# Block tables spread by one matmul, shorter routing arithmetic and new stage orders in a linear-attention and mixture-of-experts kernel

**Profile.** The page is one execution under the profiler, slowest core; times in us unless marked ns, Lnnn a source line. Parts: engine busy times, 40 slices in busy tenths (PEclk is TensorE's granted clock), DMA queues, the critical chain, the costliest instruction groups (busy, mean ns, idle before and its releaser), DMA issues.

```text
span 703.6 us, 15257 instructions
## 1 busy us (share of the span) xinstructions
PE 562.6 (80%) x4689; PEld 433.0 (62%) x4689; DVE 490.3 (70%) x1618; ACT 335.5 (48%) x704; POOL 283.6 (40%) x297
## 2 busy tenths in 40 slices
PE   0558898897988979879884499978989699998840
PEld 0336675665765657656662377856768588887630
DVE  2656989988899888898879735655664233334897
ACT  1436565374563745638441166534445355554420
POOL 3000000170440704407053276377777365655550
PEclk9969999898998999989887589999999999999985
DMA  5960705071160621707293355566666455569997
GB/s 152 294 90 2 90 20 73 10 175 35 66 152 10 158 51 57 161 1 174 44 336 149 95 148 160 136 180 183 202 192 192 134 171 172 160 202 406 407 397 251
DMA packets 63518, 107.10 MB, mean 152 GB/s; under 512 B 10320, under 2 KB 42448, under 8 KB 63440
## 3 DMA queue, kind: packets, MB, share of 16 engines
q1 hardware_dynamic: 42640, 62.23, 33.4%
q0 software_dynamic: 13056, 36.46, 15.5%
q10 hardware_dynamic: 7744, 7.44, 3.1%
HBM read 48.48 MB, written 45.02 MB: 133 GB/s over the span
## 4 chain that ended last, share of the span: by engine, by line
PE 43%; DVE 22%; issue 10%; ACT 10%; DMA 8%; POOL 5%; SPq 2%; ACTq 0%; DVEq 0%; POOLq 0%
PE gate_up L1551 11%; PE misc L1070 5%; PE y L1568 5%; PE misc L1163 3%; DMA front_parts<-rows_by_expert 3%; PE misc L1531 3%; DVE sc_lo L760 3%; PE num L1144 3%; POOL expert_results L1393 3%; DMA expert_results<-q_stack,target 3%; ACT token_rows L602 2%; PE misc L1181 2%; PE misc L1081 2%; ACT front_parts L544 2%; PE scores L1104 2%
## 5 line engine op out<-in xcount | busy, mean ns | idle before, releaser
L492 POOL DMA_INDIRECT rows_by_expert<-token_rows,row_index x128 | 128.4, 1003 | 298.2 <-DVE token_rows L906 261.6
L1393 POOL DMA_INDIRECT expert_results<-q_stack,target x144 | 144.1, 1001 | 87.5 <-ACT q_stack L1415 54.4
L1551 PE MATMUL gate_up<-we,bT 128*128 x576 | 152.7, 389 | 1.9 <-DVE act L1476 0.8
L1551 PEld LDWEIGHTS gate_up<-we,bT 128*128 128x128 f32 x576 | 105.1, 195 | 17.3 <-issue 6.2
L760 DVE SCALAR_TENSOR_TENSOR sc_lo<-scores,sc_hi 128x512 f16<-128x512 f32 x128 | 81.8, 682 | 14.9 <-ACT sc_hi L581 14.6
L581 ACT ACTIVATE sc_hi<-scores 128x512 f16<-128x512 f32 x128 | 69.1, 595 | 38.1 <-PE scores L1111 37.8
L1568 PE MATMUL y<-we,actT 128*128 x288 | 75.7, 385 | 11.5 <-DVE actT L1483 6.2
L1415 ACT ACTIVATE q_stack<-y,weight_target 128x256 f32<-128x256 f32 x144 | 60.4, 470 | 44.2 <-DMA expert_results<-q_stack,target 24.7
L1476 DVE TENSOR_TENSOR act<-silu,gate_up 128x256 f32<-128x256 f32 x72 | 30.3, 421 | 71.4 <-ACT silu L1407 71.4
L1401 ACT ACTIVATE bT<-misc 128x512 f32<-128x512 f32 x72 | 42.9, 597 | 74.6 <-PE misc L1531 70.7
L1568 PEld LDWEIGHTS y<-we,actT 128*128 128x128 f32 x288 | 53.5, 191 | 24.4 <-issue 17.3
(11 more groups left out here) (230 smaller groups left out, 1112.1 us busy)
## 6 DMA issues: line engine op xcount, KB each, us to landing
front_parts<-rows_by_expert SPq DMA_DIRECT2D x144, 134.0 KB
results<-expert_results SPq DMA_DIRECT2D x16, 1024.0 KB, 10.3
we<-wexp SPq DMA_DIRECT2D x16, 384.0 KB, 9.6
x_all<-x SPq DMA_DIRECT2D x8, 512.0 KB, 9.3
q_stack<-qT_hi SPq DMA_DIRECT2D x32, 128.0 KB
k_stack<-kT_hi SPq DMA_DIRECT2D x32, 128.0 KB
out<-x_all ACTq DMA_DIRECT2D x16, 256.0 KB, 7.0
expert_results<-q_stack,target POOLq DMA_INDIRECT x144
```

Of the source, the lines that this page charges most:

```text
L492: pool.indirect_dma_start(out=xg[:, :], out_offset=bass.IndirectOffsetOnAxis(ap=idx[:, f % 2, j * TOPK + k:j * TOPK + k + 1], axis=0), in_ ...
L1393: pool.indirect_dma_start(out=y4[:, :], out_offset=bass.IndirectOffsetOnAxis(ap=ids[n % NEXT][:, h, :], axis=0), in_=yb[n % NYB][:, h, :], ...
L1551: i = pe.matmul(out, xT[n % NXT][:, k, h * P:(h + 1) * P], w, start=(k == 0), stop=(k == KD - 1))
```

**Old kernel.**

| | before |
|---|---|
| median of 3 runs | 707.73 us (705.73 to 709.41) |
| profiled execution | 705.44 us, span 703.6 us |
| granted TensorE clock, mean | 0.911 |
| TensorE busy (share of the span) | 562.6 us (80%) |
| VectorE busy | 490.3 us (70%) |
| ScalarE busy | 335.5 us (48%) |
| GpSimd busy | 283.6 us (40%) |

**Task.**

```python
def block(x):
    x = x + attention(layernorm(x))
    return x + experts(layernorm(x))

def attention(x):                      # causal linear attention, chunks of 128
    q, k, v = (heads(x @ W.T) for W in (Wq, Wk, Wv))
    q, k = elu(q) + 1, elu(k) + 1
    for qb, kb, vb in chunks(q, k, v):
        scores = (qb @ kb.T) * tril
        out = (qb @ S + scores @ vb) / (qb @ z + scores.sum(-1)) + 1e-12
        S, z = S + kb.T @ vb, z + kb.sum(0)
    return out @ Wo.T

def experts(x):
    scores = sigmoid(x @ gate.T)                       # 16 experts
    choice = scores + e_bias
    group = top2(choice.reshape(T, 4, 4)).sum(-1)      # keep the 2 best of 4 groups
    idx = top_k(where(in_kept_group, choice, 0), 4)    # 4 experts a token
    w = scores[idx] / (scores[idx].sum() + 1e-20)
    return sum_k w[k] * (silu(x @ gate_proj[idx[k]].T) * (x @ up_proj[idx[k]].T)) @ down_proj[idx[k]].T
```

**Change tried.**

- Block tables: each block now sits on a partition of its own. A comparison of the experts' block counts with the partition number, with two sums, gives the block's row step and expert as one number each on its partition. These numbers are multiplied onto diagonals (the identity, and a table of base-16 digits), and one matmul with ones (`tw0`, on TensorE) spreads them to all partitions; `tables` reads the result from PSUM. Both tables go this way; the twelve stages `ge0` to `ge11` are gone, and the class ends are computed in `tb0`.
- Group comparison: one subtraction and one comparison with a tiny negative or zero threshold instead of four operations. Mask of the kept groups, keys and the two reciprocal roots: one operation fewer each.
- Constants for this are made by GpSimd (13 instead of 11 pieces) and VectorE at the start; `router0` goes from the front to the first tile.
- The stage orders of TensorE, ScalarE and VectorE change in every kind of tile.

```diff
-        "last": ["sc1", "nm0", "aT3p", "pr3p", "aT0", "sc2", "nm1", "gT0p", "pr0", "gR0p", "sc3", "gB0p", "aT1", "nm2", "pr1",
-                 "gC0p", "aT2", "nm3", "pr2", "aT3", "pr3"],
+        "last": ["aT3p", "sc1", "nm0", "pr3p", "aT0", "nm1", "sc2", "gT0p", "pr0", "gR0p", "sc3", "gB0p", "aT1", "tw0", "nm2",
+                 "pr1", "gC0p", "nm3", "aT2", "pr2", "aT3", "pr3"],
...
-        "both": ["xTs", "sl1", "su1", "qe0", "at0", "po3p", "ss0", "qe1", "qs0", "qs1", "gN0p", "ke0", "sl2", "ke1", "lnS2",
-                 "ks0", "ks1", "po0", "ss1", "su2", "at1", "vs0", "r0p", "sl3", "r1p", "ss2", "vs1", "su3", "at2", "r2p", "r3p",
-                 "po1", "r4p", "kts0", "lnN2", "r5p", "kts1", "sl0n", "r6p", "r7p", "ss3", "r8p", "at3", "po2", "su0n", "r9p"],
+        "both": ["xTs", "sl1", "su1", "qe0", "at0", "po3p", "qe1", "ss0", "qs0", "gN0p", "qs1", "lnS2", "ke0", "sl2", "ke1",
+                 "at1", "ss1", "ks0", "po0", "ks1", "su2", "r0p", "vs0", "r1p", "sl3", "ss2", "vs1", "r2p", "r3p", "su3", "at2",
+                 "po1", "lnN2", "r4p", "kts0", "r5p", "kts1", "r6p", "sl0n", "r7p", "r8p", "ss3", "at3", "po2", "su0n", "r9p"],
...
-        "last": ["sl1", "su1", "at0", "ss0", "po3p", "cnt0", "gN0p", "sl2", "su2", "ss1", "at1", "fst0", "po0", "fst1", "sl3",
-                 "fst2", "r0p", "su3", "r1p", "fst3", "fst4", "po1", "r2p", "fst5", "ss2", "r3p", "at2", "r4p", "r5p", "r6p",
-                 "r7p", "r8p", "r9p", "ss3", "at3", "po2", "po3", "done0"],
+        "last": ["sl1", "ss0", "su1", "at0", "po3p", "cnt0", "gN0p", "fst0", "ss1", "fst1", "sl2", "fst2", "po0", "at1", "su2",
+                 "sl3", "r0p", "r1p", "r2p", "fst3", "r3p", "r4p", "r5p", "at2", "r6p", "ss2", "r7p", "r8p", "r9p", "po1",
+                 "su3", "at3", "po2", "ss3", "po3", "done0"],
...
         def gN(phase, t, f, n, name):
             dve.wait_ge(s_rs2, 2 * f + 2)
-            chain(dve.tensor_tensor(nw[:, 2, :], nw[:, 1, :], nw[:, 1, :], ALU.mult))
+            chain(dve.scalar_tensor_tensor(nw[:, 2, :], nw[:, 1, :], -0.5, nw[:, 1, :], ALU.mult, ALU.mult))
             chain(dve.scalar_tensor_tensor(nw[:, 2, :], mvs[:, :, 1], LN_EPS, nw[:, 2, :], ALU.add, ALU.mult))
-            chain(dve.tensor_scalar(nw[:, 2, :], nw[:, 2, :], -0.5, 1.5, ALU.mult, ALU.add))
...
-            dve.tensor_tensor(cmp_[0][:, :, :, :], new, old, ALU.is_gt)
-            chain(dve.tensor_tensor(cmp_[1][:, :, :, :], new, old, ALU.is_equal))
-            chain(dve.tensor_tensor(cmp_[1][:, :, :, :], cmp_[1][:, :, :, :], lower, ALU.mult))
-            chain(dve.tensor_tensor(cmp_[0][:, :, :, :], cmp_[0][:, :, :, :], cmp_[1][:, :, :, :], ALU.add))
+
+            chain(dve.tensor_tensor(cmp_[:, :, :, :], new, old, ALU.subtract))
+            chain(dve.tensor_tensor(cmp_[:, :, :, :], cmp_[:, :, :, :], lower, ALU.is_gt))
...
+        def on_partitions(passed, step, expert, b):
+
+
+            n = passed.shape[1]
+            at_ = seg_scratch[:, 0:2 * n].rearrange("p (a e) -> p a e", a=2)
+            dve.scalar_tensor_tensor(at_[:, 0, :], passed, pcol, step, ALU.is_le, ALU.mult)
+            chain(dve.scalar_tensor_tensor(at_[:, 1, :], passed, pcol, expert, ALU.is_le, ALU.mult))
+            chain(dve.tensor_reduce(place[:, 0:2], at_, AX.X, ALU.add))
+            chain(dve.tensor_scalar(place[:, 0:1], place[:, 0:1], row_p, 1.0 / P, ALU.add, ALU.mult))
+            dve.tensor_scalar(diagonal[:, 0:b], ident[:, 0:b], place[:, 0:1], None, ALU.mult)
+            dve.tensor_scalar(diagonal[:, P:P + 2 * NB // PACK], digits[:, 0:2 * NB // PACK], place[:, 1:2], None, ALU.mult).then_inc(s_tw, 1)
+
+        def tables(bank, u, b, first):
+
+            dve.wait_ge(s_mr[bank], u + 1)
+            n, w = b.stop - b.start, slice(b.start // PACK, b.stop // PACK)
+            high = P + NB // PACK
+            d = b_m[bank]
+            dve.tensor_scalar(row_table[:, b], d[:, 0:n], float(P), first, ALU.mult, ALU.add)
+            chain(dve.tensor_scalar(rowid[:, b], d[:, 0:n], float(P), first, ALU.mult, ALU.add))
+            dve.tensor_scalar(rowid[:, b], rowid[:, b], pcol, None, ALU.add)
+            chain(dve.tensor_scalar(wordf[:, w], d[:, high:high + w.stop - w.start], float(NE ** 3), None, ALU.mult))
+            dve.tensor_tensor(wordf[:, w], wordf[:, w], d[:, P:P + w.stop - w.start], ALU.add).then_inc(s_mf[bank], 1)
+            dve.wait_ge(s_mf[bank], u + 1)
             dve.tensor_copy(words[:, w], wordf[:, w]).then_inc(s_tab, 1)
...
-            elif n in (3, 4):
-                half = NA // 2
-                b = slice((n - 3) * half, (n - 2) * half)
-                chain(dve.tensor_tensor(ge, bnum[:, b].unsqueeze(2).to_broadcast([P, half, NE]),
-                                        inc_.unsqueeze(1).to_broadcast([P, half, NE]), ALU.is_ge))
-                chain(dve.tensor_reduce(of[:, b], ge, AX.X, ALU.add))
-                chain(dve.tensor_tensor(ge, ge, step.unsqueeze(1).to_broadcast([P, half, NE]), ALU.mult))
-                chain(dve.tensor_reduce(rowid[:, b], ge, AX.X, ALU.add))
+                on_partitions(inc_, step, digits[:, DELTA:DELTA + NE], NA)
             else:
-                rows_of(slice(0, NA), float(IDLE))
-                pack(slice(0, NA))
+                bank, u = turn(phase, t, "tw0")
+                tables(bank, u, slice(0, NA), float(IDLE))
...
+        def tw(phase, t, f, n, name):
+
+            bank = free(phase, t, name)
+            end = phase == "end"
+            pe.wait_ge(s_tw, 2 if end else 1)
+            pe.wait_ge(s_rz, 2)
+            w = diagonal.shape[1]
+            pe.matmul(b_m[bank][:, 0:w], ones[:, :], diagonal[:, :], start=True, stop=True).then_inc(s_mr[bank], 1)
```

More of the change, by code:

```diff
@@ L52 @@
 ROWS = IDLE + NE * REGION
-NNUM = 498
+NNUM = 355 + 2 * 144 // 6 + 48
 PACK = 6
@@ L65 @@
 SEG = NCLASS * NE
-GROUPS = 6
+DELTA = 2 * NB // PACK
 PASSES = ((0, 0), (0, 1), (1, 0))
@@ L143 @@
          6: ["r2"], 7: ["r3"], 8: ["r4"], 9: ["r5"], 10: ["gC0", "r6", "r7"], 11: ["r8"], 12: ["r9"], 13: ["pads0"], 14: ["tb0"],
-         15: ["tb1"], 16: ["tb2"], **{17 + n: [f"ge{n}"] for n in range(2 * GROUPS)}, 29: ["of0"], 30: ["of1"]}
+         15: ["tb1"], 16: ["tb2"], 17: ["of0"], 18: ["tw0"], 19: ["of1"]}
 LEFT = JT // 2 * TOPK
@@ L148 @@
     LATER.setdefault(_n, []).append(f"d{_n}")
-END_TURNS = {"gT1a": 0, "gT0a": 0, "gT2b": 1, "gT0b": 1, "gR0": 2, "gC0": 3}
+END_TURNS = {"gT1a": 0, "gT0a": 0, "gT2b": 1, "gT0b": 1, "gR0": 2, "gC0": 3, "tw0": 4}
 FRONT_KINDS = ("router", "idle", "wqk", "wmax", "wscale", "wvo", "lnS", "lnG", "lnN", "xT", "xTs", "q", "k", "qe", "ke", "qs", "ks", "v", "vs", "kt", "kts")
-BANK_KINDS = ("xT", "gT", "q", "k", "v", "kt", "aT", "pr", "gR", "gC")
+BANK_KINDS = ("xT", "gT", "q", "k", "v", "kt", "aT", "pr", "gR", "gC", "tw")
 OFFSETS = {"": 0, "n": 1, "p": -1, "m": -2}
@@ L169, in attention_turns @@
              for u in ([name + "a", name + "b"] if split_name(name)[0] in ("xT", "gT") else [name])]
-    assert len(names) % 2 == 0
+    assert len(names) % 2 == 0 or phase == "last"
     return {u: (n % 2, n // 2) for n, u in enumerate(names)}
@@ L267, in attention @@
      comb, wsum, x2T, lgT, selh, upper, ones, consts, slotbase, vsel, topv, eq, idx, excl_, incl,
[L268 to L274, removed]
+     tm, firsts, steps, place, diagonal, counted, full, ends, nseg, seg_scratch, nw, st2, mvs, rstd2, nmr) = g["router"]
+    dest0, slot0, idle_id, idle_to, nowhere, row0, padoff, pcol, before, row_p, digits = (
+        consts[:, a:b] for a, b in ((0, 16), (16, 32), (32, 48), (48, 64), (64, 80), (80, 96), (96, 97), (97, 98), (98, 354),
+                                    (354, 355), (355, NNUM)))
     def sb(name, shape, dt):
@@ L370, in attention @@
     s_ext = sem("targets_ready")
+    s_tw = sem("diagonals_ready")
     turns = {phase: attention_turns(phase) for phase in ("front", "first", "both", "late", "last")}
@@ L473, in gpsimd @@
                 (48, 64, [[P, NE]], T * TOPK + IDLE, 1), (64, 80, [[P, NE]], T * TOPK, 1), (80, 96, [[REGION, NE]], IDLE, 0),
-                (96, 240, [[1, NB]], 0, 0), (240, 241, [[0, 1]], -1, 1), (241, 242, [[0, 1]], 0, 1),
-                (242, NNUM, [[1, NE], [-1, NE]], 0, 0)):
+                (96, 97, [[0, 1]], -1, 1), (97, 98, [[0, 1]], 0, 1), (98, 354, [[1, NE], [-1, NE]], 0, 0),
+                (354, 355, [[0, 1]], 0, P), (355, 355 + DELTA, [[-3, 2], [-PACK, NB // PACK]], 0, 1),
+                (355 + DELTA, NNUM, [[0, NCLASS], [1, NE]], 1, 0)):
             pool.iota(numbers[:, first_:end], pattern, base=base, channel_multiplier=by).then_inc(s_num, 1)
@@ L498, in attention @@
     N_INIT = 7
-    NUMBERS = 11
+    NUMBERS = 13
     def scalar(act):
@@ L688, in lnN @@
             dve.wait_ge(s_rs, f + 1)
-            chain(dve.tensor_tensor(n1[:, 2, :], n1[:, 1, :], n1[:, 1, :], ALU.mult))
+            chain(dve.scalar_tensor_tensor(n1[:, 2, :], n1[:, 1, :], -0.5, n1[:, 1, :], ALU.mult, ALU.mult))
```

(106 more changed lines are left out.)

**Outcome.** Faster: a run takes 4.1% less time than it did.

The kernel after takes 678.22 us (median of 4 runs, 676.16 to 681.68), the kernel before 707.19 us beside it: 0.9593 of its time, 95% interval 0.9543 to 0.9642.

What follows compares the result with a forecast made beforehand. The prediction took VectorE to bound attention, and TensorE and GpSimd's scatters the expert stage. From 707.7 us it took 7.2 (first table), 5 (seven tiles) and 0.9 (tail routing), giving 694.6; it predicted 695 us, range 686 to 702.

Steps and rivals of the forecast that it cites:

- VectorE is short in attention and TensorE stands for it: Attention, to about 404 us: VectorE busiest, 43.5 of 50 us in steady tiles, 17.8 of 20 at the last tile's end.
- num of a later chunk: Last tile: TensorE was said to stand 16.66 us with num of the third chunk to come.
- the 50 us that it went by: Steady attention tiles: the window in which the prediction counted VectorE busy for 43.5 us.
- The first table leaves 7.2 us of the standing time: End of last tile: 9.2 + 0.6 us of old work replaced by 2.6 us, so 7.2 us go.
- the standing time: Last tile: TensorE's wait of 16.66 us from 377.94 us, while VectorE builds the block tables.
- the shorter routing 0.9 us more: Tail of attention: the second last tile's routing falls there and its shortening gives 0.9 us more.
- the 9.5 us that the forecast leaves: Last tile: TensorE's standing time expected to fall from 16.7 us to about 9.5 with the new tables.
- Starts that much earlier: Expert stage: nothing else holds it back that late, so it starts earlier by the 7.2 us saved.
- Six dropped operations and the new orders are together 0.7 us a tile: Attention tiles: six operations of 0.17 to 0.22 us dropped, about 0.7 us a tile, 5 us over seven, orders included.
- The late tables count as zero: Expert stage, bound by TensorE and GpSimd's scatters: removing twelve pieces of table work gives 0 to 2 us, counted zero.
- The strongest way to a slower kernel, 2 us lost per tile by the orders: Seven tiles lose 2 us each by orders and the spreading-matmul wait, tail gains only 5: 717 us; slower by over 0.5%, 0.04.

**Why the prediction was right on the side and wrong on the size.**

The main cause of the 29 us is the new stage orders, all three lists together; they are about half of it. Put on the kernel before with nothing else they gave 14.9 us (690.37 us, ratio 0.9786), and taken from the kernel after they cost 16.3 us (694.54 us). VectorE's idle time is what shrank, not its work: over four steady tiles VectorE works 156.7 us in the kernel before and 156.3 us with the new orders alone, but is idle for 20.8 and 14.1 us. Tables and shorter arithmetic together gave 10.8 us with the old orders and 12.2 us with the new ones (690.37 to 678.22), close to what the forecast had for everything.

- **VectorE is short in attention and TensorE stands for it.** Right for the end of the last tile, though TensorE stood there for the routing's selection, not for num of a later chunk: VectorE began to write the selection at 394.28 us and TensorE went on at 394.60. In the steady tiles the forecast called VectorE the busiest, but the two engines were level: in the 50 us that it went by TensorE is busy for 44.61 us and VectorE for 43.50, over four tiles for 155.3 and 156.7. The Trainium skill, Perfetto Trace Analysis, section Identifying the Most-Contended Engine, says to optimise the engine of highest occupancy first. This case's runs agree only in part: with shorter arithmetic alone that engine had 3.7 us less to do in four tiles, and the kernel took 0.9989 of its time (0.9956 to 1.0021).
- **The first table leaves 7.2 us of the standing time, and the shorter routing 0.9 us more.** About right in size. From VectorE's count of the blocks, which the table is made from, to the end of attention it took 31.7 us before, 25.7 with the new tables alone, and 24.8 with tables and shorter arithmetic at the old orders: 6.0 and 0.9 us. The 1.2 us that are missing are near the 1.4 us by which TensorE's two stands there, 4.2 us at the spreading matmul and 6.7 at the routing's, are above the 9.5 us that the forecast leaves. The forecast had seen the wait of VectorE for that matmul as its way to a slower kernel; TensorE's wait for VectorE's diagonals came instead. "Starts that much earlier" did not hold for the tables alone: the eighth tile ahead of the count was 2.9 us longer with them, so that from that tile's start attention was only 3.1 us shorter. No run shows why.
- **Six dropped operations and the new orders are together 0.7 us a tile.** This is the step that failed. A tile fell by 2.8 us (44.4 to 41.5), and from the third to the eighth tile that is 14.1 us, where the forecast had 5 us for seven tiles. The forecast priced the operations from their durations and gave the orders nothing of their own, though the 20.8 us of VectorE's idle time in four tiles, 5.2 a tile, stood in the trace before and was what orders can take. The orders alone gave 1.8 us a tile (44.4 to 42.6). The arithmetic gave 0.2 us a tile with the old orders and 1.1 us with the new ones (42.6 with orders alone, 41.5 with everything; the new tables alone left the tile at 44.4). With the old orders VectorE worked 3.7 us less in four tiles and idled 2.8 us more.
- **The late tables count as zero.** Not refuted. The expert stage is 3.8 us shorter between the two profiles, but it spread from 293.9 to 300.0 us over the kernels run, and with the new orders and the old late tables it was 296.2 us too.
- **The strongest way to a slower kernel, 2 us lost per tile by the orders.** It did not come with the lists as a whole. A part of them does more than that: VectorE's new list alone made tiles of 48.7 us, 4.3 us more each, and a kernel of 728.67 us, 3.2% slower.

Why the lists only pay together: each engine takes its stages in the order of its list, so a stage moved forward on one engine is a wait unless its input moves too. With its new list alone VectorE waited 8.3 us in four tiles, after 2.6 with the old one, for a square root of ScalarE's that the routing's norm needs; ScalarE's old list has it behind three more stages of the projections. With ScalarE's new list that wait was gone and the kernel was at 702.02 us; with TensorE's new list instead it stayed and the kernel was at 724.44 us. The root is only part: VectorE's waits for TensorE's projections (11.4 us) and for the routing's transposes (8.3 us) fell to 3.5 and 3.8 us with ScalarE's list too, and no run moved the root alone. The Trainium skill, PSUM — Partial Sum Buffer, section Engine vs sequencer instructions, says that the queues of ScalarE, VectorE and GpSimd are strict FIFO and that matmuls start in program order. By that rule no engine steps round a late input, and the traces agree: the wait for the root came once in each of the four tiles, always at the same stage, 2.1 us at the longest.

What stays open is the share of TensorE's clock, and with it which came first, the shorter waits or the faster matmuls. Over the four tiles TensorE is idle for 22.2 us before and 21.9 after, and busy for 155.3 and 144.3 us with the same instructions; the granted clock is 0.90 and 0.97, where 0.50 is the level of 1.2 GHz and 1.00 that of 2.4 GHz. Four output projections took 1.13 us at one place of a steady tile before and 1.90 us at another, behind a stand at the routing's matmul gC0p (chain of waits: start, duration):

```profile
198.06 1.13 PE misc L1163 x4
...
220.89 1.90 PE misc L1163 x4
```

The clock alone does not set the tile: at 0.91 a steady tile took 45.3 us (two stages swapped in TensorE's list alone) and 44.2 us (shorter arithmetic alone), at 0.90 44.4 us (the kernel before), and at 0.89 47.8 us (VectorE's and TensorE's new lists). The chain of waits does not settle it: of the four tiles TensorE has 79.8 us in it and VectorE 59.8 before, 80.8 and 48.9 with the new orders alone, 69.8 and 54.9 in the kernel after. No run held the clock and changed the order, so how the 11.3 us split between shorter waits and faster matmuls was not settled. The Trainium skill, TensorE: Matmul & The Clock Gate, in its part on the clock gate, calls the throttled level the default that activity releases; the trace agrees in so far as the clock of the last 20 us of attention before, with TensorE busy for 5.4 of them, is 0.50.

**What to carry to other kernels.**

Where several engines run fixed lists, price an order by the idle time of the engine that has least of it in the stretch, not by what the operations cost. As long as that engine's work stays the same, this idle time is the most that orders can give, and removed work can come back as waits until the lists fit. Read who waits for whom after each step, and move the producer's stage in its own list together with the consumer's; one list alone (VectorE's, in two kinds of tile) cost 3.2% here where all three gained 2.1%. A helper matmul put into such a list should stand behind the point where its operand is there: here TensorE stood 4.2 us for it, with the work of a chunk behind it in the list.

**What the runs showed of the hardware.**

- Parts did not add up: 2.7 us (arithmetic by the medians, not distinct from none), 3.4 us (tables) and 14.9 us (orders) alone make 21.0 us, all together 29.0 us.
- A VectorE operation on 128x64 took 225 ns and one on 128x4 161 ns; on 128x624 it was 0.81 us. The Trainium skill, VectorE: DVE Perf Modes, in its section on the TRN2 errata, tells of a fixed latency that each instruction pays; these rows agree, sixteen times the elements cost 64 ns more. So the new first table, 12 operations for 19 before, falls from 9.2 to 2.5 us by width more than by count.
- The granted clock moved with the orders of stages alone, from 0.90 to 0.94 over the steady tiles, and to 0.84 with VectorE's list alone.
